# Output projection of batch 1 head by head, with a kept PSUM slot and a new order of other work

### Which function is being tuned?

```python
def attention(q, kv, Wq, Wk, Wv, Wo, bo):       # q: 224 x 512, kv: 750 x 384 for each batch
    qh, kh, vh = (_split_heads(z) for z in (q @ Wq.T, kv @ Wk.T, kv @ Wv.T))
    scores = jnp.einsum('bhqd,bhkd->bhqk', qh, kh) * scale
    attn = jax.nn.softmax(scores, axis=-1)
    ctx = jnp.einsum('bhqk,bhkd->bhqd', attn, vh)
    return merged(ctx) @ Wo.T + bo
x = x + attention(_layernorm(x), ctx_768, Wq, Wk, Wv, Wo, bo)

g = bitlinear(_layernorm(x), w_gate)            # act_quant(x) @ weight_quant(w).T
u = bitlinear(_layernorm(x), w_up)
x = x + bitlinear(jnp.square(relu(g)) * u, w_down)   # 512 -> 2048 -> 512
```

### What does the change do?

Unit `OP 1 h` multiplies head h (0, 1, 2) by its 128 rows of the output weight, for both halves of the rows, in two banks of one slot that is kept until `O 1 1`; `O 1 0` and `O 1 1` then do head 3 alone, into the same two banks. `OP 1 0` stands after `T 1 2 1`, `OP 1 1` after `T 1 3 1`, `OP 1 2` after `XQ 1`. Slots are no longer taken in turn: each unit takes the one whose last user stands farthest back in `SEQ`, the kept one excepted. GpSimd computes the four low parts of the output weight, which DVE did. The order of other units and nearly all entries of `PLAN` are new; only those of the vector engine around the second layer norm of batch 1 are shown.

```diff
 SEQ = [
-    ("K", 0, 0), ("K", 0, 1), ("K", 0, 2), ("K", 0, 3), ("V", 0, 0), ("XT", 0, 0), ("XT", 0, 1), ("V", 0, 1),
-    ("Q", 0, 0), ("V", 0, 2), ("S", 0, 0, 0), ("S", 0, 0, 1), ("S", 0, 1, 0), ("S", 0, 1, 1), ("Q", 0, 1),
-    ("T", 0, 0, 0), ("T", 0, 0, 1), ("S", 0, 2, 0), ("S", 0, 2, 1), ("PV", 0, 0), ("T", 0, 1, 0), ("T", 0, 1, 1),
-    ("K", 1, 0), ("WS", 0), ("K", 1, 1), ("PV", 0, 1), ("XT", 1, 0), ("XT", 1, 1), ("S", 0, 3, 0), ("S", 0, 3, 1),
-    ("Q", 1, 0), ("Q", 1, 1), ("T", 0, 2, 0), ("T", 0, 2, 1), ("S", 1, 0, 0), ("S", 1, 0, 1), ("PV", 0, 2),
-    ("T", 0, 3, 0), ("T", 0, 3, 1), ("S", 1, 1, 0), ("S", 1, 1, 1), ("K", 1, 2), ("PV", 0, 3), ("T", 1, 0, 0),
-    ("S", 1, 2, 0), ("T", 1, 0, 1), ("V", 1, 0), ("O", 0, 0), ("WS", 1), ("S", 1, 2, 1), ("O", 0, 1), ("V", 1, 1),
-    ("V", 1, 2), ("K", 1, 3), ("PV", 1, 0), ("T", 1, 1, 0), ("T", 1, 1, 1), ("S", 1, 3, 0), ("S", 1, 3, 1),
-    ("PV", 1, 1), ("T", 1, 2, 0), ("T", 1, 2, 1), ("PV", 1, 2), ("T", 1, 3, 0), ("T", 1, 3, 1), ("WS", 2), ("PV", 1, 3),
-    ("XQ", 0), ("XQ", 1), ("O", 1, 0), ("O", 1, 1), ("G", 0, 0), ("G", 0, 1), ("G", 0, 2), ("XQ", 2), ("G", 0, 3),
-    ("G", 1, 0), ("XQ", 3), ("G", 1, 1), ("G", 1, 2), ("G", 1, 3), ("G", 2, 0), ("G", 2, 1), ("G", 2, 2), ("G", 2, 3),
-    ("G", 3, 0), ("G", 3, 1), ("D", 0), ("D", 1), ("HT", 3, 0), ("HT", 3, 1), ("D", 2), ("D", 3)]
+    ("K", 0, 0), ("K", 0, 1), ("K", 0, 2), ("K", 0, 3), ("V", 0, 0), ("V", 0, 1), ("XT", 0, 0), ("XT", 0, 1),
+    ("V", 0, 2), ("Q", 0, 0), ("S", 0, 0, 0), ("S", 0, 0, 1), ("S", 0, 1, 0), ("S", 0, 1, 1), ("Q", 0, 1),
+    ("T", 0, 0, 0), ("T", 0, 0, 1), ("S", 0, 2, 0), ("S", 0, 2, 1), ("PV", 0, 0), ("T", 0, 1, 0), ("K", 1, 0),
+    ("T", 0, 1, 1), ("K", 1, 1), ("WS", 0), ("PV", 0, 1), ("XT", 1, 0), ("XT", 1, 1), ("S", 0, 3, 0),
+    ("S", 0, 3, 1), ("Q", 1, 0), ("Q", 1, 1), ("T", 0, 2, 0), ("T", 0, 2, 1), ("S", 1, 0, 0), ("S", 1, 0, 1),
+    ("PV", 0, 2), ("T", 0, 3, 0), ("S", 1, 1, 0), ("T", 0, 3, 1), ("K", 1, 2), ("S", 1, 1, 1), ("PV", 0, 3),
+    ("V", 1, 0), ("WS", 1), ("T", 1, 0, 0), ("O", 0, 0), ("T", 1, 0, 1), ("V", 1, 1), ("S", 1, 2, 0), ("O", 0, 1),
+    ("S", 1, 2, 1), ("V", 1, 2), ("K", 1, 3), ("PV", 1, 0), ("T", 1, 1, 0), ("T", 1, 1, 1), ("S", 1, 3, 0),
+    ("S", 1, 3, 1), ("PV", 1, 1), ("T", 1, 2, 0), ("T", 1, 2, 1), ("OP", 1, 0), ("PV", 1, 2), ("T", 1, 3, 0),
+    ("T", 1, 3, 1), ("OP", 1, 1), ("WS", 2), ("PV", 1, 3), ("XQ", 0), ("XQ", 1), ("OP", 1, 2), ("O", 1, 0),
+    ("O", 1, 1), ("G", 0, 0), ("G", 0, 1), ("G", 0, 2), ("G", 0, 3), ("XQ", 2), ("XQ", 3), ("G", 1, 0), ("G", 1, 1),
+    ("G", 1, 2), ("G", 1, 3), ("G", 2, 0), ("G", 2, 1), ("G", 2, 2), ("G", 2, 3), ("G", 3, 0), ("G", 3, 1),
+    ("D", 0), ("D", 1), ("HT", 3, 0), ("HT", 3, 1), ("D", 2), ("D", 3)]
...
+def slots_of_units():
+
+    last, user, slots, before, held = [-1] * SLOTS, [None] * SLOTS, [], [], None
+    for j, u in enumerate(SEQ):
+        joint = u[0] == "OP" or u[:2] == ("O", B - 1)
+        if joint and held is not None:
+            slot, freed_by = held, None
+        else:
+            slot = min((n for n in range(SLOTS) if n != held), key=lambda n: (last[n], n))
+            freed_by = user[slot]
+        if joint:
+            held = None if u == ("O", B - 1, QT - 1) else slot
+        last[slot], user[slot] = j, u
+        slots.append(slot)
+        before.append(freed_by)
+    return slots, before
+
+
+SLOT_OF, FREED_BY = slots_of_units()
+
+
 def slot_of(j):
 
-    return j % SLOTS
+    return SLOT_OF[j]
+
+
+def joint(b):
+
+    return ("OP", b, 0) in AT
+
+
+def out_columns(b, q):
+
+    first = q * BANK if joint(b) else 0
+    return slice(first, first + D)
 
 
...
     "vector": {
...
-        ("O", 1, 1): [("stats", LN2[1], 0), ("centre", 1, 0)],
-        ("G", 0, 0): [("stats", LN2[1], 1), ("centre", 1, 1), ("newton", LN2[1])],
-        ("G", 0, 1): [("rows", 1), ("cut", DOWN, 1)],
-        ("G", 0, 3): [("peak", 0, 0, 2)],
-        ("G", 1, 0): [("peak", 0, 2, 2)],
-        ("XQ", 3): [("scale", 0)],
...
+        ("G", 0, 0): [
+            ("stats", LN2[1], 0), ("stats", LN2[1], 1), ("centre", 1, 0), ("centre", 1, 1), ("newton", LN2[1])],
+        ("G", 0, 1): [("rows", 1)],
+        ("XQ", 3): [("peak", 0, 0, 2), ("peak", 0, 2, 2), ("cut", DOWN, 2), ("scale", 0)],
...
-GPSIMD_STEPS = [("low", "kv", 0)]
+GPSIMD_STEPS = [("low", "kv", 0), ("low", "O", 0), ("low", "O", 2), ("low", "O", 3), ("low", "O", 1)]
...
-                    nc.vector.tensor_tensor(x1[b][:, q, :], psum[slot][0:QR, 0:D], x1[b][:, q, :], ALU.add)\
+                    nc.vector.tensor_tensor(x1[b][:, q, :], psum[slot][0:QR, out_columns(b, q)], x1[b][:, q, :], ALU.add)\
...
                 elif kind == "O":
 
-                    to, rows = u[0:QR, 0:D], slice(a[0] * QR, (a[0] + 1) * QR)
-                    for h_ in range(H):
+                    to, rows = u[0:QR, out_columns(b, a[0])], slice(a[0] * QR, (a[0] + 1) * QR)
+                    heads = range(H - 1, H) if joint(b) else range(H)
+                    for h_ in heads:
                         nc.tensor.matmul(to, c_hi[:, h_, rows], w_lo["O"][:, h_, :], start=h_ == 0, stop=False)
                         nc.tensor.matmul(to, c_hi[:, h_, rows], w_hi["O"][:, h_, :], start=False, stop=False)
                     if a[0] == 0:
                         wait_low_part(("PV", b, H - 1))
-                    for h_ in range(H):
+                    for h_ in heads:
                         last = nc.tensor.matmul(to, c_lo[:, h_, rows], w_hi["O"][:, h_, :], start=False, stop=h_ == H - 1)
+                elif kind == "OP":
+
+                    for q in range(QT):
+                        to, rows = u[0:QR, out_columns(b, q)], slice(q * QR, (q + 1) * QR)
+                        last = product(to, both(c_hi, c_lo, ALL, a[0], rows),
+                                       both(w_hi["O"], w_lo["O"], ALL, a[0], ALL), a[0] == 0, False)
                 elif kind == "XQ":
                     for k in range(KD):
                         last = nc.tensor.transpose(turned16(slot, KD)[:, k, :], xq[:, b, k * 128:(k + 1) * 128],
...
                 if kind == "PV":
                     wait_high(("T", b, a[0], QT - 1))
+                if kind == "OP":
+                    wait_low_part(("PV", b, a[0]))
                 if kind == "O" and a[0] == 0:
                     for k in range(H if b == 0 else 0):
                         wait_low(pe, "O", k)
@@ -1312,10 +1355,10 @@
 
             def wait_slot(j):
 
-                if j < SLOTS:
+                u = FREED_BY[j]
+                if u is None:
 
                     return
-                u = SEQ[j - SLOTS]
                 if u[0] == "S":
                     pe.wait_ge(exp_done, head_tile(*u[1:]))
                 elif u[0] == "O":
```

More of the change, by code:

```diff
@@ L167 @@
     "scalar": {
[L168 to L180, removed]
+        ("K", 0, 0): [("high", "V", 1), ("high", "V", 0)],
+        ("K", 0, 1): [("high", "V", 2)],
+        ("K", 0, 3): [("high", "Q", 0), ("high", "Q", 3), ("guess", LN1[0])],
+        ("V", 0, 0): [("high", "Q", 2), ("high", "O", 1)],
+        ("V", 0, 2): [("high", "Q", 1), ("sum", GATE, 0)],
@@ L181 @@
+        ("Q", 0, 0): [("sum", GATE, 1)],
+        ("S", 0, 0, 0): [("high", "O", 0), ("sum", GATE, 2)],
+        ("S", 0, 2, 0): [("normalise", 0, 1, 1), ("kv", 1, 0), ("kv", 1, 1)],
+        ("S", 0, 2, 1): [("kv", 1, 2)],
+        ("K", 1, 0): [("guess", LN1[1])],
+        ("T", 0, 1, 1): [("sum", GATE, 3)],
+        ("WS", 0): [("high", "O", 2)],
+        ("S", 0, 3, 0): [("normalise", 0, 2, 0)],
         ("S", 1, 0, 0): [("sum", UP, 0)],
         ("S", 1, 1, 0): [("sum", UP, 1)],
-        ("S", 1, 1, 1): [("normalise", 1, 0, 0)],
@@ L184 @@
[L184 to L191, removed]
-        ("S", 1, 3, 0): [("sum", DOWN, 2)],
-        ("PV", 1, 2): [("normalise", 1, 3, 0), ("sum", DOWN, 3)],
-        ("PV", 1, 3): [("cut", UP, 2)],
@@ L195 @@
[L195 to L199, removed]
+        ("S", 1, 1, 1): [("high", "O", 3), ("sum", UP, 2)],
+        ("PV", 0, 3): [("sum", UP, 3)],
+        ("T", 1, 0, 0): [("normalise", 1, 0, 1)],
+        ("O", 0, 0): [("round", UP, 0)],
+        ("V", 1, 1): [("cut", GATE, 2)],
@@ new lines @@
+        ("S", 1, 2, 1): [("sum", DOWN, 0)],
+        ("V", 1, 2): [("cut", UP, 1), ("guess", LN2[0])],
+        ("K", 1, 3): [("sum", DOWN, 1)],
+        ("S", 1, 3, 0): [("sum", DOWN, 2)],
+        ("OP", 1, 0): [("normalise", 1, 3, 0), ("sum", DOWN, 3)],
+        ("WS", 2): [("cut", UP, 2)],
+        ("PV", 1, 3): [("round", DOWN, 3)],
+        ("OP", 1, 2): [("round", DOWN, 2)],
+        ("G", 0, 0): [("cut", DOWN, 3), ("guess", LN2[1])],
+        ("G", 1, 0): [("cut", DOWN, 1)],
+        ("G", 1, 2): [("quantise", 0, 3)],
@@ L200 @@
+        ("G", 2, 2): [("quantise", 0, 1)],
         ("G", 3, 0): [("quantise", 1, 2), ("quantise", 1, 1)],
-        ("HT", 3, 0): [("quantise", 2, 3)],
-        ("D", 2): [("quantise", 2, 2), ("quantise", 2, 1), ("quantise", 3, 0), ("quantise", 3, 1)],
```

(61 more changed lines are left out.)

### What does the profiler show before the change?

One profiled execution on the slowest core, in us unless ns is written; L12 is line 12 of the kernel. 1 busy time (PEld: TensorE's weight loads), 2 busy tenths in 40 slices (PEclk: granted clock), 3 DMA queues, 4 the chain that ended last, 5 costly groups with the idle time before them and its releaser, 6 DMA issues.

```text
span 168.7 us, 2656 instructions; the slowest of 8 cores (166.7 to 168.7 us)
## 1 busy us (share of the span) xinstructions
PE 160.4 (95%) x997; PEld 123.1 (73%) x997; DVE 131.2 (78%) x262; ACT 127.6 (76%) x191; POOL 5.9 (3%) x14
## 2 busy tenths in 40 slices
PE   6999999999999999999999999978999999998992
PEld 2688888888798999989877889778864344443451
DVE  1356997259799899896669968889999999998831
ACT  4454898768996799999954797989896788896300
POOL 1000000000710000000000000030000000000000
PEclk9999999999999999999999999999999999999998
DMA  5899999999053009991000679924400121406812
GB/s 145 214 306 252 380 300 330 332 229 247 31 70 38 0 17 322 301 301 68 0 0 4 208 229 262 312 92 89 134 0 0 56 57 35 92 0 125 185 67 93
DMA packets 14204, 24.99 MB, mean 148 GB/s; under 512 B 7344, under 2 KB 7984, under 8 KB 12656
## 3 DMA queue, kind: packets, MB, share of 16 engines
q1 hardware_dynamic: 13600, 23.84, 49.2%
q0 software_dynamic: 512, 0.92, 3.7%
q10 hardware_dynamic: 80, 0.07, 0.1%
HBM read 21.41 MB, written 0.92 MB: 132 GB/s over the span
## 4 chain that ended last, share of the span: by engine, by line
PE 70%; ACT 10%; DVE 9%; DMA 7%; issue 3%; DVEq 0%
PE slot L1070 13%; PE slot L1243 7%; PE slot L1260 4%; DMA arrived<-in_wffn 4%; PE slot L1212 4%; PE slot L1342 3%; PE slot L1120 3%; DMA hqT<-hq 3%; PE slot L1220 3%; PE slot L1201 3%; PE slot L1224 2%; PE slot L1221 2%; ACT unused L716 2%; PE slot L1190 2%; PE slot L1207 2%
## 5 line engine op out<-in xcount | busy, mean ns | idle before, releaser
L716 ACT ACTIVATE unused<-arrived 128x2048 int8<-128x2048 f32 x12 | 23.0, 1915 | 3.0 <-DMA arrived<-in_wffn 3.0
L1243 PE MATMUL slot<-gate_cut,xqT 128*128 128x512 bf16 x48 | 18.2, 379 | 0.0
L1243 PE MATMUL slot<-up_cut,xqT 128*128 128x512 bf16 x48 | 18.2, 379 | 0.0
L1049 DVE TENSOR_TENSOR turned_lo<-slot,turned_hi 128x672 fp32r<-128x672 f32 (+1 forms) x20 | 15.5, 803 | 2.9 <-ACT turned_hi L800 2.8
L795 ACT ACTIVATE probs<-slot,negmax 112x750 f32<-112x750 f32 x16 | 14.1, 889 | 2.7 <-DVE negmax L1037 2.5
L1037 DVE TENSOR_REDUCE negmax<-slot 112x1 f32<-112x750 f32 x16 | 14.4, 928 | 0.0
L800 ACT ACTIVATE turned_hi<-slot 128x672 fp32r<-128x672 f32 (+1 forms) x20 | 13.1, 694 | 0.2 <-PE slot L1212 0.2
L1220 PE MATMUL slot<-turned_hi,v_lo 128*128 128x224 f32 x48 | 11.3, 278 | 1.6 <-ACT turned_hi L800 1.6
L1070 PE MATMUL slot<-wV_hi,kv_lo 128*128 128x512 f32 x30 | 11.9, 397 | 0.0
L1201 PE MATMUL slot<-k_lo,q_hi 128*112 128x512 f32 (+1 forms) x32 | 11.2, 349 | 0.8 <-issue 0.4
L1070 PE MATMUL slot<-wV_lo,kv_hi 128*128 128x512 f32 x30 | 11.7, 390 | 0.0
(11 more groups left out here) (158 smaller groups left out, 416.9 us busy)
## 6 DMA issues: line engine op xcount, KB each, us to landing
arrived<-in_wffn SPq DMA_DIRECT2D x12, 1024.0 KB, 10.8
kv_raw<-in_kvT SPq DMA_DIRECT2D x4, 375.0 KB, 7.8
wQ_raw<-in_wqT SPq DMA_DIRECT2D x1, 1024.0 KB, 11.6
wO_raw<-in_woT SPq DMA_DIRECT2D x1, 1024.0 KB, 14.8
xln<-in_x SPq DMA_DIRECT2D x2, 448.0 KB, 13.7
x<-in_x SPq DMA_DIRECT2D x2, 448.0 KB, 16.9
x<-in_bo POOLq DMA_DIRECT2D x4, 224.0 KB, 6.1
wK_raw<-in_wkT SPq DMA_DIRECT2D x3, 256.0 KB, 5.6
```

Of the source, the lines that this page charges most:

```text
L716: nc.scalar.activation(unused[:], arrived[:, p, :], ACT.Abs, accum_out=sums[:, m, p:p + 1])\
L1049: ins = nc.vector.tensor_tensor(lo, src, hi.bitcast(fp32), ALU.subtract)
L1243: last = nc.tensor.matmul(u[:, n * BANK:n * BANK + D], xqT[:, k, tile_rows(b)], side(m, k, a[0]), start=k == 0, stop=k == KD - 1)
```

### How long did it take before?

| | us |
|---|---|
| median of 3 runs | 170.59 (170.24 to 171.03) |
| span of the profiled execution, its slowest core | 168.7 |
| spans of the 8 cores | 166.7 to 168.7 |
| granted clock, mean of each core | 0.997 to 1.000 |
| PE busy | 160.4 (95%) |
| DVE busy | 131.2 (78%) |
| ACT busy | 127.6 (76%) |
| GpSimd busy | 5.9 (3%) |
| the 24 matmuls of `O 1 0` and `O 1 1`, 120.61 to 126.28 | 5.67 |
| two `G` units, `G 0 3` and `G 1 0`, 132.15 to 135.61 | 3.46 |

### What was expected?

TensorE was taken to bound the kernel where the change acts, so gains are its filled gaps: 1.6 + 0.2 - 0.5 = 1.3 us off 170.6 gives 169.3 us, range 167.7 to 171.5.

### Did it help?

Faster: a run takes 1.2% less time than it did.

| | before | changed |
|---|---|---|
| median, us | 170.76 (170.24 to 171.03, 4 runs) | 168.85 (168.70 to 169.07, 4 runs) |
| ratio | | 0.988, 95% interval 0.984 to 0.992 |
| span of the profiled execution, slowest core | 168.7 | 167.0 |
| spans of the 8 cores | 166.7 to 168.7 | 166.0 to 167.0 |
| DVE / ACT / GpSimd busy | 131.2 / 127.6 / 5.9 | 131.6 / 123.8 / 12.7 |

The kernel is 1.9 us, 1.2%, faster. Ratios here compare undisturbed executions alone, so that one can differ a little from the quotient of two medians.

What follows compares the result with a forecast made beforehand.

Steps and rivals of the forecast that it cites:

- The filled waits: Between the last heads' groups, `OP` units fill TensorE's 0.87 and 0.73 us waits for ACT's turned_hi: 1.6 us gained.
- What is given back: `O 1 0` and `O 1 1` end 0.7 us apart, so `XQ 2` and `XQ 3` wait 0.6 to 1 us: 0.5 us lost.
- the wait of 0.68 us at the second down unit: TensorE's wait for hqT near the end stays, as its DMA follows the same DVE chain.
- The late down pieces: TensorE's 0.38 us gap for k_lo, behind a late down piece's sum, is halved as `WS 1` comes sooner: 0.2 us gained.
- the low parts on GpSimd: Four `low O` steps go from DVE to GpSimd; TensorE did not wait for them, so they count nothing.
- The feared way to a slower kernel: One slot fewer between `OP 1 0` and `O 1 1`, plus new DVE and ACT orders: 2.5 us new waits, 171.8 us.

### Why was the prediction right, and which of its terms were not?

The forecast was 169.3 us (167.7 to 171.5), faster by over 0.5% with a chance of 0.52; measured were 168.85 us against 170.76, ratio 0.988 (0.984 to 0.992). The change multiplies three of the four heads' shares of the output projection early, between the last heads' other work. The main cause of the gain: TensorE's waits for ACT's `turned_hi` ahead of the last two `PV` units (probabilities by values) are filled with these early shares, and with the new order of the work behind them 1.0 us of it is kept on every core. The other part, up to 0.8 us, is on the slow cores alone, whose wait for late pieces of down weights is gone. With the changed kernel's tail alone (early shares and the order behind them) the kernel took 0.995 of the time before, with its head alone (the order ahead of them, no early shares) 0.995. Counted from the first `PV` unit, which leaves the start out, the tail alone brings 122.2 us to 121.2 on the six cores with little or no wait for a late piece, and the head alone brings all eight to 122.0 to 122.2.

- **The filled waits, 1.6 us: right in kind, too small.** From the second `PV` unit of batch 1 to the first gate unit TensorE took 16.9 us before and 14.6 after, 2.3 us. A listed idle time is not all that a wait costs: between the starts of the transposes before it and the matmul behind it lay 113.61 - 111.43 = 2.18 us, and 1.09 without the wait (111.81 - 110.72), so the wait of 0.87 us cost 1.09. The Trainium skill ("TensorE: Matmul & The Clock Gate", "Step-by-step: what each phase is for") says that the drain of one matmul is hidden behind the fill of the next when they follow back to back, and that an isolated one can't hide it. The direction of the difference agrees; how much of its 0.22 us is drain, no run here shows.
- **A third wait was not seen.** With the early shares undone alone, the changed kernel took 172.2 us, 3.4 us more: ACT's new order has the last `c_hi` late by 1.26 us, which the third early share covers.
- **What is given back, 0.5 us: the mechanism was half right, the size was not.** The forecast said that both halves of the projection now end together, so that DVE's chain of statistics is late for the transposes of the quantised rows, which would wait 0.6 to 1 us in place of 0.31. They do wait 0.19 + 0.79 = 0.98 us, but only the 0.19 us are for the rows. The 0.79 us, and 0.24 us more at the gate unit behind them, are for slots whose gate products stand in DVE's queue behind the chain, a consumer that the forecast left out. The stretch from the first gate unit to the sixth grew by 1.2 us. The start of the down products was given no term, and it comes 0.5 us later after the gate units: it waits 0.45 us for DVE. That the wait of 0.68 us at the second down unit stays missed as well: it fell to 0.39 us.
- **The late down pieces, 0.2 us: under-sized.** The forecast halved one core's idle time of 0.38 us. Between two `PV` units the slow cores took 5.7 to 6.0 us and the others 5.2 to 5.4; after the change all take 5.2. Rounding the up pieces sooner, so that the down pieces can be loaded sooner, was alone enough: with that in the kernel before, the time was 0.995 of before and the spread between cores in this stretch was gone. As the time is that of the slowest core, a wait on three cores of eight counts in full.
- **That the low parts on GpSimd count nothing: borne out, not isolated.** The head with them gained as much (0.995) as the earlier rounding without them (0.995).
- **The feared way to a slower kernel, one slot fewer while the early shares' slot is kept, did not show.** TensorE was busy for the whole 17.00 us from 110 to 127 us, and that slot is kept from 111.8 to 123.3 us.
- **The sum came near in part by luck.** On a usual core 2.3 - 1.2 - 0.5 + 0.3 + 0.1 = 1.0 us were gained, and 0.5 to 0.8 us more on a slow one. The filled waits were put 0.7 us too low (1.6 us, measured 2.3) and the loss behind them 0.8 us too low (0.5 us, measured 1.3), and these two errors cancel. What is left between the forecast of 1.3 us and the 1.9 us measured is mainly the late down pieces.
- **The order behind the early shares matters as much as they do**, which the forecast took into its sum without pricing it. Early shares alone, in the old order, made the kernel slower (1.006): the rows' transposes, after three gate units in place of four, waited 2.5 us, which gave the 2.2 us back, and in the profiled execution the clock then fell to its lower level on four of eight cores, 1.7 us more. With only one of these two units of transposes moved back ahead of the fourth gate unit, the changed kernel took 170.4 us: the transposes waited 1.9 us, the fourth gate product came late by as much, DVE stood still 1.82 us for it, and the down products started late.

What stays open: the changed head has a wait of 0.8 us ("issue") at 35 us on every core, which the kernel before has not; no run isolated it, and the start differs too much from core to core to tell what it costs.

### What carries over to other kernels?

Work that can be cut into shares fills waits on the engine that sets the end, but it also moves the moment at which its result is ready: look at who starts from that result, and put enough other work between. A wait of the busiest engine can come back a second time, when the next engine then waits for what was held up. A wait costs more than its listed idle time, and much more where it is long enough for the clock to fall. Where the slowest of several cores is the metric, compare one stretch over all cores: what differs there is a term of its own.

### What was not expected of the hardware?

TensorE's granted clock fell after a single wait in the middle of the kernel: in the profiled executions after 2.5 us of waiting on 4 of 8 cores, after 1.9 us on 2 of 8, and on none after waits of 1.4 us and less. In other executions of the same two kernels it was one to five cores, and none to three. Of two cores with the same wait of 2.48 us, one, whose wait ended at 130.10 us of its span, fell, and the other, at 130.18 us, kept the full clock. On a core that fell, two gate units took 5.35 us for 3.66, at a granted clock of 0.50 for 133 to 136 us.
